# Two-layer transformer block on Trainium2: in the retention stage, gate scaling, its transposition and the output products run one iteration later, with three buffers for gated values

### What is the reference?

```python
# 8 heads, dk 128, dv 256; hidden_states 2048 x 1024 per core
q, k, v = split(hidden_states @ W_qkv)          # 1024 + 1024 + 2048 columns
q, k = rotary(q, scale), rotary(k, 1 / scale)
retention = einsum('bhtd,bhsd->bhts', q, k) * dk ** -0.5 * decay_mask
out = einsum('bhts,bhsv->bhtv', retention, v)
normed = (out - mean(out)) * rsqrt(var(out) + 1e-5)     # per token and head
gate = silu(hidden_states @ W_g)
proj_out = (gate * normed) @ W_proj
```

### What does the change do?

In iteration `it`, ScalarE now computes `gs` for tile `it-3` instead of `it-2`, and does so straight after the copy of the transposed q and k, ahead of the copy of v and of the decayed key `kd`; before, `gs` came behind `kd`. The transposition and the first output half follow in the same iteration (tile `it-3`), the second half is for tile `it-4`, and the loops run to NI + 4. The copy of `gT` keeps its place behind the gate's SiLU. `gn`, `vq` and `rs`, which now live longer, get a third buffer each. No work is added or taken away.

```diff
--- before.py
+++ after.py
@@ -1216,13 +1216,13 @@
     sc = [st.buf("sc%d" % s, 256) for s in range(2)]
     S = st.buf("S", 512, F32)
     Sb = [st.buf("Sb%d" % s, 512) for s in range(2)]
-    gn = [st.buf("gn%d" % s, 512) for s in range(2)]
+    gn = [st.buf("gn%d" % s, 512) for s in range(3)]
     gs = [st.buf("gs%d" % s, 512) for s in range(2)]
     gT = [st.buf("gT%d" % s, 512) for s in range(2)]
     bst = st.buf("bst", 12, F32)
     mv = st.buf("mv", 4, F32)
-    vq = [st.buf("vq%d" % s, 2, F32) for s in range(2)]
-    rs = [st.buf("rs%d" % s, 2, F32) for s in range(2)]
+    vq = [st.buf("vq%d" % s, 2, F32) for s in range(3)]
+    rs = [st.buf("rs%d" % s, 2, F32) for s in range(3)]
     nt = [st.buf("nt%d" % s, 2, F32) for s in range(2)]
     dcy = st.buf("dcy", 8, F32)
     lnd = st.buf("lnd", 8, F32)
@@ -1241,8 +1241,8 @@
     ald = [st.dma("abs%d" % s) for s in range(4)]
 
     GR = []
-    for it in range(NI + 3):
-        for kind, i in (("qk", it), ("p1", it - 3), ("v", it), ("g", it), ("p0", it - 2)):
+    for it in range(NI + 4):
+        for kind, i in (("qk", it), ("p1", it - 4), ("v", it), ("g", it), ("p0", it - 3)):
             if 0 <= i < NI:
                 GR.append((kind, i))
     BK = {k: (0, 1, 2, 7)[m % 4] for m, k in enumerate(GR)}
@@ -1271,7 +1271,7 @@
                 e.dma_start(w[s], K.ins["l1" + n][p]).then_inc(wld[n][s].sem, wld[n][s].mark(p))
 
         def rsqrt(j):
-            r, v, t = rs[j % 2], vq[j % 2], nt[0]
+            r, v, t = rs[j % 3], vq[j % 3], nt[0]
             e.wait_ge(ve.sem, ve[("seed", j)])
             for n in range(3):
                 own(e, po)
@@ -1353,8 +1353,8 @@
                     e.wait_ge(wld["qk"][s].sem, wld["qk"][s][p])
                 vacated(e, ("qk", it))
                 proj(BK[("qk", it)], wqk[s], t).then_inc(pe.sem, pe.mark(("qk", it)))
-            if ok(it - 3):
-                pj(it - 3, 1)
+            if ok(it - 4):
+                pj(it - 4, 1)
             if ok(it):
                 if t == 0:
                     e.wait_ge(wld["v"][s].sem, wld["v"][s][p])
@@ -1374,8 +1374,8 @@
                     e.wait_ge(wld["g"][s].sem, wld["g"][s][p])
                 vacated(e, ("g", it))
                 proj(BK[("g", it)], wg[s], t).then_inc(pe.sem, pe.mark(("g", it)))
-            if ok(it - 2):
-                i = it - 2
+            if ok(it - 3):
+                i = it - 3
                 e.wait_ge(se.sem, se[("gs", i, 1)])
                 if i:
                     e.wait_ge(se.sem, se[("gT", i - 1)])
@@ -1409,8 +1409,8 @@
                                   kd[j % 2][:, h * 128:(h + 1) * 128],
                                   vv[j % 2][:, h * 256:(h + 1) * 256], start=True, stop=True)
                 mm.then_inc(pe.sem, pe.mark(("ST", j)))
-            if ok(it - 2):
-                pj(it - 2, 0)
+            if ok(it - 3):
+                pj(it - 3, 0)
 
     def vec(e):
         def xadd(it, half):
@@ -1458,8 +1458,8 @@
                     e.wait_ge(se.sem, se[("kd", it - 2, 1)])
                 own(e, ve)
                 e.tensor_add(qk[it % 2], ra, rb).then_inc(ve.sem, ve.mark(("rot", it)))
-            if ok(it - 3):
-                xadd(it - 3, 1)
+            if ok(it - 4):
+                xadd(it - 4, 1)
             if ok(j):
                 e.wait_ge(pe.sem, pe[("SC", j)])
                 if j >= 2:
@@ -1487,28 +1487,28 @@
                 for h in range(2):
                     e.bn_aggr(mv[:, 2 * h:2 * h + 2], bst[:, h * 6:(h + 1) * 6]).then_inc(
                         ve.sem, ve.mark(("mv", j, h)))
-                if j >= 2:
-                    e.wait_ge(se.sem, se[("gs", j - 2, 1)])
-                    e.wait_ge(po.sem, po[("r", j - 2, 2)])
+                if j >= 3:
+                    e.wait_ge(se.sem, se[("gs", j - 3, 1)])
+                    e.wait_ge(po.sem, po[("r", j - 3, 2)])
                 own(e, ve)
-                e.tensor_scalar_add(vq[j % 2], mv.rearrange("p (h two) -> p h two", two=2)[:, :, 1],
+                e.tensor_scalar_add(vq[j % 3], mv.rearrange("p (h two) -> p h two", two=2)[:, :, 1],
                                     1e-5).then_inc(ve.sem, ve.mark(("vq", j)))
                 own(e, ve)
-                e.tensor_single_scalar(rs[j % 2].bitcast(I32), vq[j % 2].bitcast(I32), 1,
+                e.tensor_single_scalar(rs[j % 3].bitcast(I32), vq[j % 3].bitcast(I32), 1,
                                        ALU.arith_shift_right).then_inc(ve.sem, ve.mark(("half", j)))
                 own(e, ve)
-                e.tensor_scalar(rs[j % 2].bitcast(I32), rs[j % 2].bitcast(I32), -1.0, 1597463007.0,
+                e.tensor_scalar(rs[j % 3].bitcast(I32), rs[j % 3].bitcast(I32), -1.0, 1597463007.0,
                                 ALU.mult, ALU.add).then_inc(ve.sem, ve.mark(("seed", j)))
                 e.wait_ge(se.sem, se[("g", j)])
                 for h in range(2):
-                    e.scalar_tensor_tensor(gn[j % 2][:, h * 256:(h + 1) * 256],
+                    e.scalar_tensor_tensor(gn[j % 3][:, h * 256:(h + 1) * 256],
                                            K.ps[5][:, h * 256:(h + 1) * 256],
                                            mv[:, 2 * h:2 * h + 1],
                                            gg[j % 2][:, h * 256:(h + 1) * 256],
                                            ALU.subtract, ALU.mult).then_inc(
                                                ve.sem, ve.mark(("gn", j, h)))
-            if ok(it - 2):
-                xadd(it - 2, 0)
+            if ok(it - 3):
+                xadd(it - 3, 0)
 
     def act(e):
         e.wait_ge(cld.sem, cld["diff"])
@@ -1532,6 +1532,17 @@
                     e.wait_ge(pe.sem, pe[("SC", j - 2)])
                     e.wait_ge(ve.sem, ve[("qTd", j - 2)])
                 e.copy(qkT[j % 2], K.psb[3][:, 0:512]).then_inc(se.sem, se.mark(("qkT", j)))
+            i = it - 3
+            if ok(i):
+                e.wait_ge(ve.sem, ve[("gn", i, 1)])
+                e.wait_ge(po.sem, po[("r", i, 2)])
+                if i >= 2:
+                    e.wait_ge(pe.sem, pe[("GT", i - 2)])
+                for h in range(2):
+                    e.activation(gs[i % 2][:, h * 256:(h + 1) * 256],
+                                 gn[i % 3][:, h * 256:(h + 1) * 256], AF.Copy,
+                                 scale=rs[i % 3][:, h:h + 1]).then_inc(
+                                     se.sem, se.mark(("gs", i, h)))
             if ok(it):
                 e.wait_ge(pe.sem, pe[("v", it)])
                 if it >= 2:
@@ -1543,17 +1554,6 @@
                                  qk[it % 2][:, 256 + h * 128:384 + h * 128], AF.Copy,
                                  scale=kdec[:, 2 * p + h:2 * p + h + 1]).then_inc(
                                      se.sem, se.mark(("kd", it, h)))
-            i = it - 2
-            if ok(i):
-                e.wait_ge(ve.sem, ve[("gn", i, 1)])
-                e.wait_ge(po.sem, po[("r", i, 2)])
-                if i >= 2:
-                    e.wait_ge(pe.sem, pe[("GT", i - 2)])
-                for h in range(2):
-                    e.activation(gs[i % 2][:, h * 256:(h + 1) * 256],
-                                 gn[i % 2][:, h * 256:(h + 1) * 256], AF.Copy,
-                                 scale=rs[i % 2][:, h:h + 1]).then_inc(
-                                     se.sem, se.mark(("gs", i, h)))
             if ok(it):
                 e.wait_ge(pe.sem, pe[("g", it)])
                 if it >= 2:
```

### What did one profiled run look like?

The page is one execution under the profiler, slowest core; times in us unless marked ns, Lnnn a source line. Parts: engine busy times, 40 slices in busy tenths (PEclk is TensorE's granted clock), DMA queues, the critical chain, the costliest instruction groups (busy, mean ns, idle before and its releaser), DMA issues. The chain is left out here.

```text
span 3131.3 us, 51984 instructions; the slowest of 8 cores (3076.0 to 3131.3 us)
## 1 busy us (share of the span) xinstructions
PE 2566.1 (82%) x13834; PEld 1203.5 (38%) x13834; DVE 1519.7 (49%) x2932; ACT 912.4 (29%) x1968; POOL 364.3 (12%) x1032
## 2 busy tenths in 40 slices
PE   7145899999999988677855678878788869999998
PEld 7122444544554433233322234434343323333343
DVE  3321434433443345455533556666666667456543
ACT  2111233433443310000000444445455535302520
POOL 1120000000000000000001112322222210011001
PEclk9997899999999989898977889999899979999999
DMA  7485567765975479999997452242422354245333
GB/s 210 169 183 133 109 140 158 146 132 120 177 139 117 101 155 187 175 185 184 185 210 277 101 129 71 84 113 71 121 73 94 119 181 161 96 161 188 115 114 109
DMA packets 131583, 445.99 MB, mean 142 GB/s; under 512 B 16340, under 2 KB 22100, under 8 KB 110184
## 3 DMA queue, kind: packets, MB, share of 16 engines
q0 software_dynamic: 31312, 188.76, 32.7%
q1 hardware_dynamic: 96552, 241.31, 24.0%
q10 hardware_dynamic: 3456, 12.58, 1.1%
HBM read 530.42 MB, written 71.57 MB: 192 GB/s over the span
## 5 line engine op out<-in xcount | busy, mean ns | idle before, releaser
L510 PE MATMUL psum<-mix_w,mix_hr 128*128 x1472 | 389.2, 410 | 126.6 <-DMA mix_hr<-h_sc 60.1
L510 PE MATMUL psum<-mix_w,mix_xgT 128*128 x1472 | 358.8, 387 | 17.8 <-DMA mix_w<-w1l 17.4
L1073 DVE TENSOR_TENSOR mix_acc<-mix_acc,psum 128x512 f32<-128x512 f32 x322 | 221.3, 687 | 231.0 <-PE psum L510 230.3
L510 PEld LDWEIGHTS psum<-mix_w,mix_hr 128*128 128x128 bf16 x1472 | 147.3, 102 | 354.9 <-issue 265.2
L1014 DVE COPY mix_hst<-psum 128x512 bf16<-128x512 bf16 x184 | 78.1, 424 | 364.2 <-PE psum L851 363.4
L1692 PE MATMUL psum<-xn,l1ffn_wq 128*128 128x512 bf16 x1024 | 235.4, 383 | 10.2 <-DVE l1ffn_wq L1764 10.2
L1723 PE MATMUL psum<-l1ffn_wq,l1ffn_h_g 128*128 128x512 bf16 x1024 | 233.3, 381 | 0.4 <-DVE l1ffn_s1s L1837 0.2
L1156 ACT ACTIVATE mix_h<-psum 128x512 bf16<-128x512 f32 x184 | 109.9, 597 | 354.8 <-PE psum L880 348.6
L510 PEld LDWEIGHTS psum<-mix_w,mix_xgT 128*128 128x128 bf16 x1472 | 139.2, 100 | 159.3 <-issue 33.0
L1117 ACT ACTIVATE mix_P<-psum,mix_nm 128x384 bf16<-128x384 f32 (+2 forms) x256 | 142.0, 560 | 152.0 <-DVE mix_nm L982 113.9
L1764 DVE SCALAR_TENSOR_TENSOR l1ffn_wq<-l1ffn_wf,thr_s,l1ffn_lo 128x1024 bf16<-128x1024 f32 x128 | 164.4, 1285 | 13.7 <-DVE l1ffn_lo L1762 0.5
(11 more groups left out here) (238 smaller groups left out, 3890.2 us busy)
## 6 DMA issues: line engine op xcount, KB each, us to landing
mix_w<-w1l POOLq DMA_DIRECT2D x64, 1024.0 KB, 37.4
mix_w<-w2l POOLq DMA_DIRECT2D x64, 1024.0 KB, 24.0
l1ffn_wf<-wfl SPq DMA_DIRECT2D x64, 512.0 KB, 4.4
l1ffn_wf<-wpl SPq DMA_DIRECT2D x64, 512.0 KB, 3.6
mix_hr<-h_sc SPq DMA_DIRECT2D x88, 256.0 KB, 34.4
h_sc<-mix_hst SPq DMA_DIRECT2D x40, 512.0 KB, 2.6
mix_xg<-xnT_sc SPq DMA_DIRECT2D x16, 1024.0 KB, 18.1
l1attn_tab<-rot SPq DMA_DIRECT2D x64, 256.0 KB, 4.1
```

The costliest lines, as they stand in the source:

```text
L510: it = self.e.matmul(out, lhsT, ap, **kw)
L1073: e.tensor_add(a, a, ps).then_inc(ve.sem, ve.mark(("acc", s, u)))
```

### How fast was the old version?

| | |
|---|---|
| time before, median of 3 | 3128.67 us (3120.89 to 3189.78) |
| the profiled execution | 3132.91 us; span of its slowest core 3131.3 us |
| spans of the cores | 3076.0 to 3131.3 us |
| retention stage on the profiled core | about 1827 to 2550 us |
| PE busy, whole span | 2566.1 us (82%) |
| 2650 to 3050 us, l1ffn stage | PE busy 394.59 of 400 us, granted clock 0.99 |
| 2050 to 2200 us, retention | PE busy 119.65 of 150 us, granted clock 0.92 |
| 2200 to 2350 us, retention | PE busy 120.70 of 150 us, granted clock 0.91 |

### Did it help?

Change in run time: -2.3%.

The changed kernel takes 3056.4 us (median) against 3130.13 us before in the same comparison: ratio 0.9773, 95% interval 0.9753 to 0.9793. It is faster by 2.3%, some 74 us. One of four executions of either kernel fell into a slower state that any kernel here has (3189.78 us before, 3262.63 us after); the ratio goes by the other three, whose medians are 3128.67 and 3055.53 us, and the times of the runs further on leave such executions out.

The account below looks back on a forecast made before the run. A ring through three engines bounds the retention stage, no engine being full; from 10.95 to about 9.5 us an iteration, 64 times 1.45 is 93 us, less 3 for drain and a little at stalls: 3038 us, range 3005 to 3075.

Parts of the forecast that it names:

- a second ring through VectorE's mask product: Retention stage: state update through mask sc, outputs, back to the next state update; closes right behind at 9.44 us an iteration.
- the ring: Retention stage: VectorE rotation, ScalarE kd then gs, TensorE transposition, outputs, VectorE state update; 10.95 us an iteration before.
- That TensorE would not become full: Retention stage: TensorE's need, 9.26 us an iteration in all, stays just under VectorE's ring of 9.44 us.
- TensorE's own need: Retention stage: TensorE busy 245.38 of 300 us, taken as 8.96 us of each 10.95 us iteration.
- the wait for gT: Retention stage, TensorE: gT behind the SiLU may add some 0.3 us of waiting, 9.26 us in all.
- the hand-over from the mask product to the output products: Retention stage, VectorE's mask sc to TensorE's first output matmul: taken as 0.15 us an iteration.
- the prediction's sum: VectorE's ring: 8.23 us state update to mask end, 1.06 outputs to next state update, 0.15 hand-over: 9.44 us.
- The clock: TensorE's clock should not hurt: granted at 0.93 in this stage, yet 0.99 in the busier feed-forward stage.
- those stalls: Retention stage: stalls at loads of weights and tables stay, taking a little off the gain.
- The longer drain: End of the retention stage: the longer drain costs 3 us of the 93 us gained.
- The strongest way to the other side: Denser TensorE work lowers this stage's clock to 0.75: 11.4 us an iteration, about 3158 us; slower had chance 0.03.

### Why was the prediction right, with its gain a little too high?

Said in short, the prediction was: the stage is bound by a ring (a path through several engines' orders that leads from a step of one iteration to the same step of the next) and not by an engine; the change takes the scaled gate out of that ring; behind it closes a second ring through VectorE's mask product at 9.44 us an iteration instead of 10.95; 90 us fall away, 3038 us. Measured were 3056.4 us, ratio 0.9773 (0.9753 to 0.9793), some 74 us, of which 64 lie in the retention stage. The other 10 are not shown to come from the change, so the number came out somewhat nearer than the mechanism earned: the stage alone makes about 3066 us.

**The main cause** of the gain is that the loop's ring no longer runs through ScalarE's scaled gate, for which the transposition on TensorE had waited: that wait fell from 131.5 us in 64 iterations to 2.8 us in three, and the period, the shortest usual distance of two iterations, from 10.77 to 9.86 us on all cores. The gain is the fall of the period and not the 131.5 us, most of which came back at the next wait. Over the 60 ordinary iterations of a core, mean of the eight, TensorE stood idle 1.89 us an iteration before and 1.62 us after, and was busy 9.13 and 8.26 us, since it had run part of its work at a lower clock. That the ring and not the clock makes the difference shows in the iterations that ran at the full clock in both kernels: 10.85 us before, 9.89 us after.

**That TensorE would not become full was right.** The wait moved to the next thing that TensorE does in order. It now stops ahead of the output products (118.1 us in the two largest rows of that wait), since those need VectorE's mask product, and that comes late in VectorE's own ring: state update, statistics, rotation, a residual addition, mask. From the start of the state update to the end of the mask are 8.23 us before and 8.23 us after. With only the residual addition of 0.69 us moved behind the mask, the period fell from 9.86 to 9.07 us and the ratio to before from 0.9773 to 0.9636 (3025.95 us), which shows that this ring binds after the change. It shows too that the prediction had TensorE's own need too high, at 8.96 us an iteration and 9.26 with the wait for gT: it had read it where the clock was 0.93, and with the period at 9.07 us TensorE was still idle 0.7 us of an ordinary iteration.

**The step that was mis-sized** is the hand-over from the mask product to the output products. The prediction took 0.15 us; it measured 0.57 us. TensorE's program waits there for five things one after the other, and the mask, which comes last in time, stood first; the four others, long met, were gone through only afterwards. With the mask's wait moved to the end and nothing else changed, the hand-over was 0.14 us, the period 9.43 us, against 9.44 in the prediction's sum, and the ratio to before fell from 0.9773 to 0.9703 (3046.94 us). The 0.42 us times 61 ordinary iterations are 26 us, about what the stage's 64 us lack of the 93 that were forecast. The Trainium skill, in Perfetto Trace Analysis, section Identifying Dependency Chains, says that an instruction that waits on several engines may have further instructions with waits inserted ahead of it. Here that would be the four waits, and the trace shows their cost only as idle time. The Trainium skill, in Advanced Engine Details and Errata, section Network/Comms, gives 50 to 100 ns for a sequencer's reading of a semaphore. Here 0.43 us over four waits are 0.11 us each, a little above.

**What the prediction named as the ring was one of two.** It followed the order on ScalarE (rotation, kd, scaled gate) and had the scaled gate's inputs ready in time. They were not: the scaled gate also needs the inverse square root, twelve small operations on GpSimd that take 4.93 us from the seed on VectorE to their end, and in 18 of 26 iterations it started 0.14 to 0.16 us after GpSimd's last one. Read from before's trace that ring is 4.93 us on GpSimd, 1.31 to the start of the transposition, 0.55 to the outputs, 1.06 to the state update and 2.92 to the next seed: 10.77 us. Any path from a step to its next turn adds up to the period; that this one binds shows in its links, which leave no slack, and in the runs. With the delay by a tile alone, the scaled gate left in its old place, the period was 10.55 us and the ratio 0.9935 (0.9909 to 0.9961): GpSimd's ring was gone, that of kd was left. With the new place alone and no delay, the commonest distance of two iterations stayed at 10.77 us and the times were 3121.64 and 3131.47 us, beside a median of 3136.4 us before: the ring of kd was gone, GpSimd's was left. In the stage the delay alone brings 20 us and the place alone 13; the two together bring 64, because the next ring is 0.7 to 0.9 us shorter than either. That the error cost the forecast nothing is luck: the change happens to break both rings at once.

**The clock helped,** where the prediction had only said that it should not hurt. From 2150 to 2450 us it was granted at 0.93 before and 0.97 after, and the mean period stood 0.24 us above the shortest before and 0.04 us after. That is 0.20 us of the 1.11 us by which the mean fell. The clock went to the lower of its two levels (0.50) 27 to 31 times in the stage of each core before, 4 to 7 times after. The matmuls that follow the long wait show it, 430 ns before and 390 after for the output projection, where those later in the iteration stayed at 383 ns. Why it fell so often behind the idle time of before (2.3 us in an iteration at full clock) and hardly behind that of after (1.7 us), no run here tells.

**What was given back** is small. Twice in the stage, just behind the issue of the next weights' loads, VectorE waits for the small load of the rotation tables, which is issued two iterations ahead; the load of the weights most likely holds it up (the core's DMA engines were busy all through 2184 to 2189 us, share 1.02), which no run tested. With shorter iterations it has less lead: VectorE's wait for that load grew from 14.4 to 24.8 us between the two profiled cores, and the two long iterations together from 37.0 to 42.1 us on the mean of all cores. The prediction had those stalls stay as they were. The longer drain of one more iteration is not to be seen in the stage's length, which the periods explain within 2 us.

**The strongest way to the other side,** a clock that falls under denser work, did not come: as the stage became denser from run to run (periods of 9.86, 9.43 and 9.07 us), the clock of the same stretch stayed at 0.97.

### What carries over to other kernels?

Where no engine is full, list every input of the instruction at which the ring closes and add up the ring through each of them, also through an engine that is busy 28% of the time, as GpSimd was here (84.35 of 300 us). Two rings of nearly the same length hide each other: breaking one brought 0.2 to 0.7%, breaking both 2.3% (2.1% in the stage itself), and then the next ring, in this case the one through the mask product, sets the gain. In front of an instruction that closes a ring, put the wait that is met last at the end of the list: that order alone was worth 0.43 us an iteration.

### What did the runs show of the hardware that was not expected?

Waits that are already met were not free on TensorE when they stood behind one that was not: four cost 0.43 us together (0.57 against 0.14 us from the mask's end to the first product). And the releaser that a trace infers can be wrong where these waits stand: for the output products after the change it named ScalarE's gate, which ended 0.43 us before them and for which they do not wait, and with the mask's wait put last it named the mask. A VectorE operation of 0.69 us in this chain cost 0.79 us, since it started 0.10 us after the one before it had ended.
